# Row panels of a graph layer: smaller transfers and fewer bytes in flight over the last ten panels

### What does this kernel compute?

```python
deg = adj.sum(axis=1)
dis = (deg + 1e-8) ** (-0.5)
a_norm = dis[:, None] * adj * dis[None, :]
h = a_norm @ x
y = x + h @ W.T + b
out = (y - y.mean(-1)) / sqrt(y.var(-1) + 1e-5)
```

### What does the change do?

The ring becomes one stretch of 16384 elements per partition (8 MB in all, as before) with up to 16 transfers in flight, each with its own semaphore slot. Up to panel 45 nothing else changes: 2 MB transfers, 8 MB in flight. From panel 46 on, transfers are 1 MB, and the bytes that may be in flight (landed and not yet added up included) go down by 1 MB every two panels: 7 MB in panels 46 and 47, 6 in 48 and 49, 5 in 50 and 51, 4 MB from panel 52. The last panel comes as 1, 1, 0.5, 0.5, 0.5, 0.25 and 0.25 MB, which is 4 MB in all. A transfer now waits for as many earlier ones as its window of bytes demands. The copy of the product out of PSUM, which stands behind the second transfer of panel 53, now stands behind the second of four instead of two.

```diff
-LAST_WIDTHS = (CHUNK, CHUNK // 2, CHUNK // 4, CHUNK // 8, CHUNK // 8)
-SLOTS = 4
+TAPER = 10
+LAST_WIDTHS = (2048, 2048, 1024, 1024, 1024, 512, 512)
+RING = 16384
+IN_FLIGHT = 16
...
+def widths_of(j):
+    if j == FAR - 1:
+        return LAST_WIDTHS
+    return (CHUNK,) * CHUNKS if j < FAR - TAPER else (CHUNK // 2,) * (2 * CHUNKS)
+
+def window_of(j):
+    return RING - CHUNK // 2 * min(4, max(0, (j - (FAR - TAPER)) // 2 + 1))
+
+def row_plan():
+    plan, at = [], 0
+    for j in range(FAR):
+        column = 0
+        for width in widths_of(j):
+            plan.append((j, column, width, at % RING))
+            column, at = column + width, at + width
+    return plan
...
+def chunks_free_before(n):
+    window, first = window_of(PLAN[n][0]), n
+    held = PLAN[n][2]
+    while first > 0 and held + PLAN[first - 1][2] <= window and n - first + 2 <= IN_FLIGHT:
+        first -= 1
+        held += PLAN[first][2]
+    return first
...
-                for n, half, columns in chunks_of(j):
-                    if n >= SLOTS:
-                        sp.wait_ge(act_summed, n - SLOTS + 1)
-                        sp.wait_ge(dve_summed, n - SLOTS + 1)
-                    sp.dma_start(row_ring[:, n % SLOTS, 0:columns.stop - columns.start], rows[j, half, :, columns])\
-                        .then_inc(rows_in[n % SLOTS], 16)
+                for n in chunks_of(j):
+                    _, column, width, at = PLAN[n]
+                    freed = chunks_free_before(n)
+                    if freed > 0:
+                        sp.wait_ge(act_summed, freed)
+                        sp.wait_ge(dve_summed, freed)
+                    part = column % CHUNK
+                    sp.dma_start(row_ring[:, at:at + width], rows[j, column // CHUNK, :, part:part + width])\
+                        .then_inc(rows_in[n % IN_FLIGHT], 16)
...
-                    if j == H_AT and c == CHUNKS - 1:
+                    if j == H_AT and c == 1:
```

More of the change, by code:

```diff
@@ L41 @@
 NORM_EPS = 1e-5
-CHUNKS = 2
-CHUNK = N // CHUNKS
-LAST_WIDTHS = (CHUNK, CHUNK // 2, CHUNK // 4, CHUNK // 8, CHUNK // 8)
-SLOTS = 4
+CHUNK = 4096
+CHUNKS = N // CHUNK
+TAPER = 10
+LAST_WIDTHS = (2048, 2048, 1024, 1024, 1024, 512, 512)
+RING = 16384
+IN_FLIGHT = 16
 LEAD = 8
@@ L60 @@
 ACT_PANELS = [t for t in range(OWN) if t not in DVE_PANELS]
+def widths_of(j):
[12 more added lines that the diff above has]
+    return plan
+PLAN = row_plan()
 def chunks_of(j):
[L65 to L68, removed]
+    return [n for n in range(len(PLAN)) if PLAN[n][0] == j]
 def chunks_until(j):
-    return chunks_of(j)[-1][0] + 1
+    return chunks_of(j)[-1] + 1
+def chunks_free_before(n):
[5 more added lines that the diff above has]
+    return first
 def build_program():
@@ L93, in sem @@
             return ctx.enter_context(nc.semaphore(name))
-        row_ring = sb("row_ring", [P, SLOTS, CHUNK])
+        row_ring = sb("row_ring", [P, RING])
         col_ring = sb("col_ring", [P, COL_SLOTS, COLX])
@@ L104, in build_program @@
         tail_y = sb("tail_y", [P, TAIL, D])
-        sums = sb("sums", [P, FAR, 1 + 2 * len(LAST_WIDTHS)])
+        sums = sb("sums", [P, FAR, 1 + 2 * max(len(widths_of(j)) for j in range(FAR))])
         deg = sb("deg", [P, OWN + FAR])
@@ L134, in build_program @@
         own_in = [sem(f"own_in{i}") for i in range(OWN_LOADS)]
-        rows_in = [sem(f"rows_in{s}") for s in range(SLOTS)]
+        rows_in = [sem(f"rows_in{s}") for s in range(IN_FLIGHT)]
         cols_in = [sem(f"cols_in{s}") for s in range(COL_SLOTS)]
@@ L178, in rows_landed @@
         def rows_landed(n):
-            return rows_in[n % SLOTS], 16 * (n // SLOTS + 1)
+            return rows_in[n % IN_FLIGHT], 16 * (n // IN_FLIGHT + 1)
         def col_landed(j):
@@ L281, in sum_chunk @@
             def sum_chunk(j, c):
-                n, _, columns = chunks_of(j)[c]
-                part = row_ring[:, n % SLOTS, 0:(columns.stop - columns.start) // 2]
+                n = chunks_of(j)[c]
+                _, _, width, at = PLAN[n]
+                part = row_ring[:, at:at + width // 2]
                 act.wait_ge(*rows_landed(n))
@@ L326, in sum_chunk @@
             def sum_chunk(j, c):
-                n, _, columns = chunks_of(j)[c]
-                width = columns.stop - columns.start
+                n = chunks_of(j)[c]
+                _, _, width, at = PLAN[n]
                 dve.wait_ge(*rows_landed(n))
-                dve.tensor_reduce(sums[:, j, 2 + 2 * c:3 + 2 * c], row_ring[:, n % SLOTS, width // 2:width],
+                dve.tensor_reduce(sums[:, j, 2 + 2 * c:3 + 2 * c], row_ring[:, at + width // 2:at + width],
                                   AX_X, ALU.add).then_inc(dve_summed, 1)
```

### What did one profiled run look like?

One profiled execution on the slowest core, in us unless ns is written; L12 is line 12 of the kernel. 1 busy time (PEld: TensorE's weight loads), 2 busy tenths in 40 slices (PEclk: granted clock), 3 DMA queues, 4 the chain that ended last, 5 costly groups with the idle time before them and its releaser, 6 DMA issues.

```text
span 846.4 us, 3158 instructions; the slowest of 8 cores (836.1 to 846.4 us)
## 1 busy us (share of the span) xinstructions
PE 363.0 (43%) x612; PEld 156.2 (18%) x612; DVE 273.3 (32%) x200; ACT 256.2 (30%) x302; POOL 191.1 (23%) x137
## 2 busy tenths in 40 slices
PE   0205353544334343525243444334352524369875
PEld 0102121211111111112111211111110201134354
DVE  0033232333333333323233333333332323343345
ACT  0033232323333333323232333333332323253344
POOL 0992212121212121121212121212121121230001
PEclk9857658565867775667668565857667675669988
DMA  8999999999999999999999999999999999999992
GB/s 276 337 336 342 335 339 340 338 342 332 344 339 341 341 340 334 338 335 339 340 342 332 340 337 344 335 334 341 339 337 341 327 334 341 331 340 340 339 297 80
DMA packets 25940, 278.48 MB, mean 329 GB/s; under 512 B 2880, under 2 KB 3008, under 8 KB 11328
## 3 DMA queue, kind: packets, MB, share of 16 engines
q1 hardware_dynamic: 25488, 277.49, 97.2%
q10 hardware_dynamic: 432, 0.79, 0.3%
HBM read 277.22 MB, written 1.05 MB: 329 GB/s over the span
## 4 chain that ended last, share of the span: by engine, by line
DMA 87%; DVE 8%; SPq 3%; issue 1%; PE 1%; ACT 0%; POOL 0%; DVEq 0%; ACTq 0%; POOLq 0%
DMA row_ring<-rows 87%; DVE sums L330 8%; SPq L195 2%; SPq L208 1%; PE ps L436 1%; SPq L200 0%; POOL rstd L271 0%; DVEq L329 0%; ACT res L316 0%; POOL dis L239 0%; ACT tail_y L295 0%; ACT row_ring L285 0%; DVE res L383 0%; SPq L207 0%; DVE stats L352 0%
## 5 line engine op out<-in xcount | busy, mean ns | idle before, releaser
L393 PE MATMUL ps<-col_ring 128*128 128x512 f32 x424 | 305.4, 887 | 445.6 <-ACT col_ring L295 445.6
L330 DVE TENSOR_REDUCE sums<-row_ring 128x1 f32<-128x2048 f32 (+2 forms) x115 | 256.4, 2230 | 527.6 <-DMA row_ring<-rows 527.6
L285 ACT ACTIVATE row_ring<-row_ring 128x2048 f32<-128x2048 f32 (+2 forms) x115 | 214.6, 1866 | 530.5 <-DMA row_ring<-rows 530.3
L235 POOL TENSOR_TENSOR col_sum<-col_sum,col_ring 128x1024 f32<-128x1024 f32 x56 | 131.1, 2340 | 537.5 <-DMA col_ring<-far_colx 536.3
L393 PEld LDWEIGHTS ps<-col_ring 128*128 128x128 f32 x424 | 119.1, 295 | 630.9 <-issue 630.9
L239 POOL TENSOR_TENSOR dis<-deg,minus_half 128x1 f32<-128x1 f32 x56 | 30.7, 549 | 85.0 <-DVE deg L336 85.0
L393 PE MATMUL ps<-own 128*128 128x512 f32 x64 | 27.6, 592 | 0.0
L295 ACT ACTIVATE col_ring<-col_ring,dis 128x256 f32<-128x256 f32 x53 | 26.1, 493 | 4.0 <-POOL dis L239 4.0
L285 ACT ACTIVATION_READ_ACCUMULATOR row_ring<-row_ring 128x1 f32 x115 | 21.4, 186 | 0.0
L403 PE MATMUL ps<-wt_sb,xt_sb 128*128 128x256 f32 x12 | 5.4, 644 | 25.7 <-DMA xt_sb<-tail_xt 25.7
L285 ACT ACT_TABLE_LOAD x1 | 1.3, 1283 | 46.3 <-DMA row_ring<-rows 46.3
(11 more groups left out here) (29 smaller groups left out, 40.2 us busy)
## 6 DMA issues: line engine op xcount, KB each, us to landing
row_ring<-rows SPq DMA_DIRECT2D x111, 2048.0 KB, 26.4
col_ring<-far_colx SPq DMA_DIRECT2D x53, 640.0 KB, 27.9
own<-own_colx SPq DMA_DIRECT2D x2, 2560.0 KB, 16.3
col_ring<-far_colx SPq DMA_DIRECT2D x3, 512.0 KB, 27.1
row_ring<-rows SPq DMA_DIRECT2D x1, 1024.0 KB, 16.6
out<-res SPq DMA_DIRECT2D x4, 256.0 KB, 2.1
row_ring<-rows SPq DMA_DIRECT2D x1, 512.0 KB, 12.6
row_ring<-rows SPq DMA_DIRECT2D x2, 256.0 KB, 5.4
```

The costliest lines, as they stand in the source:

```text
L235: pool.tensor_tensor(col_sum[:, :], col_sum[:, :], col(j), ALU.add).then_inc(col_sum_done, 1)
L285: act.activation(part, part, ACT.Copy, accum_out=sums[:, j, 1 + 2 * c:2 + 2 * c])\
L330: dve.tensor_reduce(sums[:, j, 2 + 2 * c:3 + 2 * c], row_ring[:, n % SLOTS, width // 2:width], AX_X, ALU.add).then_inc(dve_summed, 1)
L393: ins = pe.matmul(h_ps(h, i), x[:, h * P:(h + 1) * P], columns[:, i * BANK:(i + 1) * BANK], start=first, stop=last)
```

### How long did it take before?

| | |
|---|---|
| median of three runs | 842.94 us |
| the profiled execution (slowest core, core 1) | span 846.4 us |
| spans of the eight cores in it | 836.1 to 846.4 us |
| chain that ended last, by engine | DMA 87%, DVE 8% |
| busy share | PE 43%, DVE 32%, ACT 30%, POOL 23% |
| read from memory by one core | 277.22 MB, 329 GB/s over the span |
| DMA busy share, in 38 of the 40 slices | 9 tenths or more |
| GB/s in the last four slices | 340, 339, 297, 80 |

### What did the forecast say?

Transfers were taken to bound the kernel until the last 20 us. Gains of 2.8 us (last piece's wait) and 2.8 us (engine balance) gave 842.9 to 837.3 us, taken as 838.0 for smaller transfers' cost, range 834.5 to 842.0 us.

### Did it help?

New time over old: 1.0031, so close to no change.

The changed kernel takes 846.04 us (median of 13 runs) against 843.39 us (13 runs of the kernel before beside it): a ratio of 1.0031, 95% interval 1.0017 to 1.0045. It is slower by about 2.65 us.

What follows compares the result with a forecast made beforehand.

Steps and rivals of the forecast that it cites:

- an unchanged tail of 13 us: Behind the last piece: the chain of some 13 us to the end of the kernel stays.
- the last piece lands at 830 instead of 832.85 us: Last 0.25 MB piece: waiting for bytes instead of a 2 MB transfer's slot issues it earlier, 2.8 us gained.
- fewer bytes in flight hold the leaders back and give the laggards bandwidth: From 815 us on: halved bytes in flight balance the DMA engines, half of the remaining 5.6 us gained.
- The prediction's 25 GB/s: Near the end, 826 to 828 us: a lone DMA engine moved about 25 GB/s, against 21.5 in the crowd.
- may cost a little: Last ten panels: smaller transfers may cost a little, so 838.0 us was taken instead of 837.3.
- The named way to the other side: Last 100 us, 4 MB in flight: leaders idle, laggards gain nothing, 5% rate loss, about 845 us; chance of slower 0.10.

### Why was the prediction wrong?

It forecast 838.0 us, 5 us faster, as the sum of a saved wait (2.8 us) and half of the imbalance of the DMA engines (2.8 us), with an unchanged tail of 13 us. Measured were 846.04 us against 843.39, 0.31% slower. Two things failed. Both terms of the gain were far too large, the second one in its mechanism: together they promised 5.6 us, and from the landing of 184 MB to that of the last byte the changed kernel was 1.3 us slower instead. That is most of the distance between forecast and measurement. And the tail, which the forecast left as it was without a reason, grew by 1.4 us, and that is what made the change a loss.

**The main cause of the slowdown: the tail behind the last byte did not stay, since TensorE fell to its low clock there.** The means of eight cores in the traces, one execution each: 12.6 us from the last landing to the end before, 14.0 us after. The kernel is limited by transfers, and TensorE's last product (16 records of 128x256) starts only when the last row sum is in: 2.4 us behind the last landing, in all eight cores of both kernels. The 1.4 us are all in that product. Before, ScalarE scaled the last but one panel after the first piece of the last panel, 2 MB of its 4; TensorE was still at the product of that panel, or had just ended it (0.2 us at most), when the last byte came, and in six cores of eight, though not in the slowest, the last product ran at granted clock 1.0, in 3.69 us. After, that first piece is 1 MB, with 3 MB still to come, and these come more slowly too; TensorE is done 2.2 to 4.6 us ahead of the last landing in seven of eight cores, its clock falls to 0.5 and the last product takes 5.3 to 6.2 us. What shows it: with ten unused products added to the whole changed kernel, only there to keep TensorE busy until the last piece is in, the tail was 12.5 us and the kernel took 840.13 us against 839.88 (ratio 1.0002, 0.9982 to 1.0021) instead of 1.0031; and with nothing but the seven new pieces of the last panel and waits for room in bytes put into the kernel before, the tail was 13.6 us and the ratio 1.0016 (0.9997 to 1.0036), where the old five pieces with the same waits gave 12.4 us and 0.9998. The Trainium skill, in "TensorE: Matmul & The Clock Gate", Part 1, says that the default state is throttled and activity releases the throttle. The trace agrees: the same product took 3.69 us after 1.41 us of idle time and 5.55 us after 5.07 us. In the eight timed variants (edits of the changed kernel, or parts of the change alone) the ratio goes with this, though the ranges meet: where six or more cores had their last product at the full clock it was 0.9998 to 1.0012 (four kernels), where it was at most two, 1.0010 to 1.0022 (four kernels), and 1.0031 for the changed kernel. The mean core was 0.0 to 0.6 us behind that of the kernel before in the first four and 0.8 to 2.0 us in the other four. The single intervals are about 0.15 to 0.2% wide on each side and overlap, so the share of the tail is known better from the traces (1.4 us) than from the times.

**Step "the last piece lands at 830 instead of 832.85 us", 2.8 us: right in kind, too large.** With only this wait changed, the last 4 MB landed in 10.1 us instead of 11.0, and the kernel took 837.37 us against 837.30. In the trace of before, the piece ahead of the last had landed at 830.86 us, so 2.0 us were the most that could be had on that core; on the mean core it was 0.9 us, and the time shows nothing of it.

**Step "fewer bytes in flight hold the leaders back and give the laggards bandwidth", 2.8 us: the first half came true, the second brought almost nothing.** Leaders are the DMA engines of a core that are ahead of the others, laggards those behind. The last engine was 8.4 us behind the median one before and 2.2 us after, four megabytes ahead of the end. But the last byte did not land sooner. From 184 MB landed to 220 MB took 115.3 us before and 114.8 after: the laggards won 0.5 us. The last 4 MB then took 12.9 us instead of 11.0. What the laggards gain from idle neighbours was already being used in the kernel before: at the end, when the leaders had stopped, the laggards sped up. With the last pieces waiting for room alone, the last 4 MB took 10.1 us; if each engine moves a sixteenth of them, 0.26 MB, that is an estimated 26 GB/s, against 340 / 16 = 21. (The prediction's 25 GB/s came from one window of 2 us; the same division gives 21.0, 19.0, 22.5 and 16.4 GB/s for the four stretches of 5 us from 815 to 835 us.) A common finish gives that up: 4.19 MB at the 340 GB/s of all sixteen are 12.3 us. The prediction counted the gain of balance and not this loss. To come out ahead, the total rate would have had to hold, and it did not: the eight cores together read 2,559 GB/s from 740 to 820 us against 2,677. Between two kernels that differ in the bytes in flight alone (8 MB to the end, or down to 4 MB; 1 MB transfers, scaling and copy later in both), 4 MB gained 2.2 us up to 220 MB (114.2 us against 116.4) and lost 1.5 us in the last 4 MB (12.0 against 10.5). So the laggards did win there, and gave most of it back.

**Where that rate went.** Three things are in the traces; with what the laggards won they come to the 1.3 us of the mean core. How much each one took was not measured in the times. First, the way down from 8 to 4 MB: on the slowest core the DMA share was 0.92 and 0.77 in 740 to 750 and 750 to 760 us, while the last engine of a transfer was 10.5 to 6.9 us behind the median one: those ahead had to wait. (Last three columns of the windows: granted clock, DMA share, GB/s.)

The changed kernel, core 2:

```profile
740.00:750.00 10.00, 7.76 (x24) 4.32 (x24) 3.93 (x5) 3.61 (x7) 0.48 (x1) 0.67 0.92 310
750.00:760.00 10.00, 7.32 (x10) 3.12 (x11) 4.31 (x4) 7.48 (x16) 6.90 (x4) 0.56 0.77 254
760.00:780.00 20.00, 20.00 (x48) 8.90 (x47) 7.47 (x9) 7.52 (x15) 1.11 (x2) 1.00 0.99 310
```

The kernel before, core 1:

```profile
740.00:750.00 10.00, 5.78 (x14) 2.79 (x14) 4.73 (x3) 4.40 (x5) 0.00 (x0) 0.61 0.97 335
750.00:760.00 10.00, 5.31 (x18) 3.10 (x18) 2.86 (x3) 6.01 (x12) 7.41 (x4) 0.73 0.99 341
760.00:780.00 20.00, 20.00 (x46) 8.75 (x45) 8.36 (x6) 7.60 (x8) 1.11 (x2) 0.96 1.00 339
```

Second, the copy of the product made both summing engines wait 3.5 us at panel 53, and the DMA share fell to 0.70 from 810 to 815 us; with the copy placed later that wait is gone, and the last 4 MB take 12.0 us. In the times it does not show: the kernel with the unused products still has that wait, at 1.0002. Third, transfers of 1 MB: with 8 MB in flight and 1 MB transfers the 36 MB took 115.7, 116.2 and 116.4 us in three kernels, with 2 MB transfers and the same waits 114.5 and 114.7 in two, about 1.5 us less (115.3 in the kernel before, on a chip with 0.3 to 0.8% less rate). That a transfer of 1 MB "may cost a little" was in the prediction, unpriced. Each of these is smaller than the spread of the times.

**The named way to the other side** was a rate that falls by 5% for 100 us because laggards do not speed up, with 845 us. The time is near it, and a fall of the rate was there too (4.4% from 740 to 820 us). But it is not the cause: the last engine reached 220 MB no later (114.8 us against 115.3), 4 MB in flight from the first panel on read 340 GB/s and lost 0.7% of the chip's rate, and the changed kernel with 8 MB in flight to the end still took 1.0022 of the time before (1.0009 to 1.0036).

Open: the times do not separate the tail from the transfers beyond doubt, since the interval of the run with unused products (to 1.0021) overlaps that of the changed kernel (from 1.0017), and they were taken on different chips. And why 1 MB transfers with 8 MB in flight lose rate is not explained.

### What carries over to other kernels?

When the feed of a kernel is re-cut near its end, look at what hangs on the borders of the pieces: here the first piece of the last panel decides when the last but one product starts, and so whether TensorE is still at its full clock for the product that ends the kernel. Price the tail again; here it was not a constant. Uneven DMA engines need not be a loss of their own: here the laggards sped up when the leaders stopped, so count what a common finish gives up before counting what it wins.

### What did the runs show of the hardware?

The 16 DMA engines of a core drift apart. At 220 MB of 224 the last was 5.0 to 11.2 us behind the median one in the kernel before, and 1.5 to 2.8 us in the changed one; over all kernels it was 3.6 to 13.7 us with 8 MB in flight and 0.6 to 4.5 us with 4 MB. The bytes in flight limit how far they drift. Between two kernels that differ in the bytes in flight alone, the transfers from 184 MB to the end differed by 0.7 us.

In the two profiled executions neighbouring cores finished close to each other: 0 and 1 at 843.4 and 846.4 us, 2 and 3 at 836.6 and 836.1 before; 836.1 and 838.7, 848.3 and 847.5 after. Over the 13 executions of the changed kernel this is weak: the two cores of a pair were 2.2 us apart on average, cores of different pairs 3.0 us. The Trainium skill, in "HBM Reference", Specifications (TRN2), says that two cores share a domain of about 716 GB/s. The traces agree as far as they go, with about 340 GB/s in each core of a pair. A core's place in the order changed from run to run.

Full DMA share is not full rate. With 1 MB transfers and 8 MB in flight, windows of the slowest core from 760 to 780 us (last columns: clock, DMA share, GB/s); the second row is the kernel with 2 MB transfers and waits by bytes:

```profile
760.00:780.00 20.00, 20.00 (x48) 8.89 (x47) 7.48 (x7) 7.31 (x13) 0.56 (x1) 1.00 1.01 326
```

```profile
760.00:780.00 20.00, 20.00 (x48) 8.86 (x47) 8.67 (x6) 8.01 (x10) 0.64 (x2) 1.00 1.01 346
```

All engines count as busy in both, at 326 and 346 GB/s. No run here tells why.
